# A four-layer graph network on one core: edge cells of 256 sources by 128 targets in place of 128 by 256

## The chip, the cores and the metric

The kernel runs on one core of one Trainium2 chip. The metric is the time of the whole program on the device in microseconds (us), as the median of several runs. Besides, one execution was taken by the hardware profiler; its trace is what the rows below come from. The engines are PE (TensorE: matmuls; PEld is its weight loads), DVE (VectorE), ACT (ScalarE), POOL (GpSimd) and SP (SyncE, whose queue, SPq, issues most transfers).

## The reference

3125 nodes with 128 features, 100,000 edges sorted by target, 32 relation types. Sources are uniform; targets are drawn as 3125 u² with u uniform, so low targets have many more edges. Four pre-norm residual layers:

```python
h = relu(layernorm(x)); x = x + L0(h)  # spectral-norm GCN, weight sigmoid(edge_weight), self loops
h = relu(layernorm(x)); x = x + L1(h)  # relu(sum_e norm_e * (h[src] @ W_rel[type]) + bias + h @ loop_weight)
h = relu(layernorm(x)); x = x + L2(h)  # prelu(sum at src of edge_weight * (h @ W.T)[dst] + bias)
h = relu(layernorm(x)); x = x + L3(h)  # GCN, norm, silu, then GAT of two heads, norm, silu
```

## The kernel before

All of it is one program of stages, each a block in which the five engines run lists of their own and wait on semaphores.

A **cell** is the set of edges with sources in one tile of 128 nodes and targets in one window of 256 (W = 256). There are 25 source tiles (NT) and 13 target windows (NW), so 325 cells (CELLS), numbered window by window. The edges are sorted into cells. A **dense block** is 128 sorted edges (784 with padding: DENSE); a **chunk** is the part of a dense block that lies in one cell (1120 with padding: T). A chunk is turned into one-hot matrices on DVE, and sums over its edges are matmuls on PE.

- `prepare`, `sort_edges`: fields of the edges, a histogram by cell, prefix sums (a scan over the 25 source tiles), then 784 indirect stores by POOL, each of 128 records, to their sorted places.
- `chunk_tables`: per chunk, on the chip, the offsets that PE reads as registers: source tile (TILE), target column (COLUMN), accumulation bank (BANK), eviction slot (SLOT) and others. It splits the node table into three bf16 parts.
- `pass_zero` (layer 0): 140 batches of eight chunks. Of four chunks, PE gathers the rows with a bf16 one-hot of the sources (`oh_src`, line 889) against the three parts (line 961), and ACT copies them out (line 866); of the other four, POOL fetches the rows with one indirect transfer each (line 850). DVE builds the weighted one-hot of the targets, 256 wide (line 894), and PE adds rowsᵀ @ one-hot to transposed sums in PSUM (line 968). At the end ACT copies these (line 879), PE turns them back (line 1003), and DVE goes on (line 939).
- `relation_tables`: h @ W_rel for all 32 relations, written to HBM.
- `pass_one` (layer 1, and the matrices of the layers after): chunk by chunk, in pairs. POOL fetches dense blocks of relation rows into a ring of 32 (line 1161). DVE builds four one-hots per chunk (lines 1185 to 1188): targets, targets times relation weight (both f32, 256 wide), sources times edge weight (f32, 128), and sources (bf16, 128). PE makes the cell's count matrix (line 1253, sources by targets, bf16), its raw weight matrix (line 1256, targets by sources, two halves), and the layer's sums (line 1264, two halves of the window). When a cell's last chunk is done, ACT copies the counts and raw weights from one of five slots (SLOTS) of PSUM (line 1130), derives a penalty from the counts (line 1131) and clears the slot (line 1141). SP stores `cell` (256 KB, 2 KB a row) and `pen` (64 KB), lines 1109 and 1111. DVE waits before a pair for `slot_free`, `rows_ready` and for PE's sums of three pairs earlier.
- `layer2`: for each of the 25 source tiles, 1.7 MB of raw weights are loaded and summed against the table in 26 products (line 1371); two buffers.
- `gcn`: for each of the 13 windows, 3.2 MB of counts, and 25 products per target tile (line 1499); two buffers. An f32 product goes as two instructions on PE, as the rows show them.
- `gat`: counts and penalties are loaded by groups of target tiles and blocks of source tiles (line 1594, one transfer per window), ahead of their use.

Nothing orders the engines beside the semaphores and the order of each engine's list.

## Time and profile before

| | us |
|---|---|
| median of three runs (4431.5 to 4438.71) | 4438.6 |
| the profiled execution | 4430.59 |
| its span | 4428.9 |
| PE, DVE, POOL, ACT busy in the span | 3365.9, 3367.2, 2496.3, 1230.8 |

By stage, in us from the start of the span: preparation to 118, sort to 1165, tables to 1243, pass zero to 1973, its norm and the relation tables to 2215, pass one to 3468, its norm and layer 2's products to 3531, layer 2's sums to 3703, GCN to 3883, GAT to 4429. Busy time is the time in which an engine executes; the limit of a stage is read from who waits for whom in it, not from the largest busy time.

### The profile page before, as it was taken

How to read it: one execution, taken by the hardware profiler on the slowest of the kernel's cores; microseconds unless marked ns; L12 is line 12 of the kernel's file. 1: busy time of each engine (PE TensorE's matmuls, PEld its weight loads, DVE VectorE, ACT ScalarE, POOL GpSimd, SP SyncE). 2: the span in 40 equal slices, each digit the busy share in tenths (PEclk: the TensorE clock that was granted, in tenths of full speed). 3: DMA queues.
4: the chain of work that ended last, by engine and by line, in shares of the span. 5: the costliest groups of instructions: out<-in, count | busy, mean ns of one | idle time of the engine just before them, and what ended most of it. 6: DMA issues, size and time to landing. Idle time of an engine off the chain costs nothing. (4 is left out here: it accounts for less than half of the span.)

```text
span 4428.9 us, 86927 instructions
## 1 busy us (share of the span) xinstructions
PE 3365.9 (76%) x23859; PEld 2787.9 (63%) x23860; DVE 3367.2 (76%) x12194; ACT 1230.8 (28%) x2439; POOL 2496.3 (56%) x2323
## 2 busy tenths in 40 slices
PE   3545454544379999978888999999999688967885
PEld 2222222222257777763388999999998588957775
DVE  9888888888467776764388999999998522279996
ACT  0000000000011111113211233445556200158887
POOL 1577777777357777750077777666552000027886
PEclk9665555555579999998999999999999899989998
DMA  2000000000443333345622234444444277745542
GB/s 80 3 3 3 3 3 3 3 3 3 44 82 79 77 77 78 76 54 216 264 76 79 90 118 132 138 141 158 155 159 157 85 246 231 253 123 155 162 128 67
DMA packets 378864, 443.56 MB, mean 100 GB/s; under 512 B 77492, under 2 KB 309772, under 8 KB 374535
## 3 DMA queue, kind: packets, MB, share of 16 engines
q1 hardware_dynamic: 310535, 348.89, 24.7%
q0 software_dynamic: 68096, 91.43, 9.3%
q8 instruction: 163, 2.67, 0.3%
q14 instruction: 70, 0.57, 0.0%
HBM read 269.77 MB, written 170.34 MB: 99 GB/s over the span
## 5 line engine op out<-in xcount | busy, mean ns | idle before, releaser
L1161 POOL DMA_INDIRECT p_rows<-nodes,index x784 | 791.3, 1009 | 615.9 <-DMA p_releases<-releases 240.2
L397 POOL DMA_INDIRECT records<-stage,pos x784 | 779.0, 994 | 362.2 <-issue 238.1
L505 PE MATMUL rank_ps<-oh_cell,rest 128*128 128x328 bf16 x784 | 349.9, 448 | 501.6 <-DVE lin L440 500.3
L1256 PE MATMUL p_banks<-p_weighted_src,p_one_dst 128*128 128x128 f32 x4480 | 664.5, 277 | 0.0
L850 POOL DMA_INDIRECT p_fetched<-nodes,p_index x560 | 542.2, 968 | 178.4 <-issue 161.0
L1264 PE MATMUL p_banks<-p_rows,p_weighted_dst 128*128 x4480 | 611.1, 280 | 35.9 <-issue 34.8
L1256 PEld LDWEIGHTS p_banks<-p_weighted_src,p_one_dst 128*128 128x128 f32 x4480 | 600.2, 193 | 14.9
L1264 PEld LDWEIGHTS p_banks<-p_rows,p_weighted_dst 128*128 128x128 f32 x4480 | 553.1, 194 | 51.9 <-issue 50.3
L1885 POOL TENSOR_TENSOR hT<-hT,gat_cnt 128x1024 f32<-128x1024 f32 (+2 forms) x88 | 185.7, 2124 | 606.2 <-DVE hT L1780 606.1
L894 DVE TENSOR_SCALAR p_one_dst<-iota_f,p_stage 128x256 f32<-128x256 f32 x1120 | 379.5, 410 | 176.7 <-PE p_sums L968 176.5
L505 PEld LDWEIGHTS rank_ps<-oh_cell,rest 128*128 128x128 bf16 x784 | 103.7, 132 | 640.0 <-issue 571.7
L1185 DVE TENSOR_SCALAR p_one_dst<-iota_f,p_stage 128x256 f32<-128x256 f32 x1120 | 388.3, 347 | 100.5 <-PE p_banks L1264 39.5
L1186 DVE TENSOR_SCALAR p_weighted_dst<-iota_f,p_stage 128x256 f32<-128x256 f32 x1120 | 456.7, 408 | 0.0
L1130 ACT ACTIVATE p_cell<-p_banks 128x512 f32<-128x512 f32 x325 | 194.2, 598 | 751.5 <-PE p_banks L1256 741.3
L1187 DVE TENSOR_SCALAR p_weighted_src<-iota_f,p_stage 128x128 f32<-128x128 f32 x1120 | 377.2, 337 | 0.0
L507 PE MATMUL rank_ps<-oh_cell,tri 128*128 128x328 bf16 x784 | 359.6, 460 | 0.0
L1253 PE MATMUL p_banks<-p_one_dst,p_one_src 128*128 128x256 bf16 x1120 | 314.2, 281 | 57.0 <-DVE p_one_src L1188 40.1
L440 DVE CUSTOM_DVE_ANT_0 junk<-oh_cell,rank_ps 128x328 bf16<-128x328 bf16 x784 | 339.6, 485 | 2.9 <-PE rank_ps L507 2.5
L415 DVE TENSOR_SCALAR oh_cell<-iota_cell,stage 128x328 bf16<-128x328 f16 x784 | 199.7, 317 | 144.9 <-ACT stage L377 144.9
L377 ACT ACTIVATE stage<-edge 128x112 f32 (+1 forms) x98 | 28.7, 296 | 974.4 <-DMA records<-stage,pos 968.2
L968 PE MATMUL p_sums<-p_one_dst,p_fetched 128*128 128x256 f32 x1120 | 272.5, 386 | 29.5 <-DMA p_fetched<-nodes,p_index 29.0
L1188 DVE TENSOR_SCALAR p_one_src<-iota_w,p_stage 128x128 bf16<-128x128 bf16 x1120 | 293.1, 262 | 0.0
(361 smaller groups left out, 6079.0 us busy)
## 6 DMA issues: line engine op xcount, KB each, us to landing
cells<-p_cell SPq DMA_DIRECT2D x325, 256.0 KB
nodes<-rt_y SPq DMA_DIRECT2D x25, 2048.0 KB, 6.3
l_adj<-cells SPq DMA_DIRECT2D x25, 1664.0 KB, 6.8
gcn_cnt<-cells SPq DMA_DIRECT2D x13, 3200.0 KB, 11.8
gat_cnt<-cells SPq DMA_DIRECT2D x60, 640.0 KB, 5.8
pen<-p_pen SPq DMA_DIRECT2D x325, 64.0 KB
gat_pen<-pen SPq DMA_DIRECT2D x60, 320.0 KB, 6.4
p_srcs<-src_rows SPq DMA_DIRECT2D x140, 128.0 KB, 3.0
```

What stands on the lines that cost most here:

```text
L397: nc.gpsimd.indirect_dma_start(D["records"][:, :], bass.IndirectOffsetOnAxis(ap=pos[b][:, k:k + 1], axis=0), stage[:, b, k, 0:NR], None).t ...
L440: last = nc.vector.tensor_tensor_reduce(out=junk[:, k, :], in0=oh[:, q % NG, k, :], in1=acc[k][:, :], scale=1.0, scalar=0.0, op0=ALU.mult, ...
L505: nc.tensor.matmul(acc[k][:, :], M["rest"][0:P, 0:P], oh[:, (q - 1) % NG, k, :], start=False, stop=True, skip_group_check=True)
L507: last = nc.tensor.matmul(acc[k][:, :], M["tri"][0:P, 0:P], oh[:, q % NG, k, :], start=False, stop=True, skip_group_check=True)
L850: nc.gpsimd.indirect_dma_start(fetched[:, n % NB, k, :], None, D["nodes0"][:, :], bass.IndirectOffsetOnAxis(ap=index[:, at:at + 1], axis=0 ...
L894: ins = nc.vector.tensor_scalar(od[:, b % 2, k, :], M["iota_f"][:, :], stage[:, b, k, D_LOC:D_LOC + 1], stage[:, b, k, W_SIG:W_SIG + 1], A ...
L1161: nc.gpsimd.indirect_dma_start(rows[:, k % RING, :], None, D["nodes1"][:, :], bass.IndirectOffsetOnAxis(ap=M["index"][:, k:k + 1], axis=0) ...
L1185: nc.vector.tensor_scalar(od[:, j, k, :], M["iota_f"][:, :], f(D_LOC), None, ALU.is_equal)
L1186: nc.vector.tensor_scalar(ow[:, j, k, :], M["iota_f"][:, :], f(D_LOC), f(W_REL), ALU.is_equal, ALU.mult)
L1187: nc.vector.tensor_scalar(os[:, j, k, :], M["iota_f"][:, 0:P], f(S_LOC), f(W_RAW), ALU.is_equal, ALU.mult)
L1256: ins = nc.tensor.matmul(banks[:, bass.ds(slots[k] + (SUMS + W + half * P), P)], od[:, j, k, half * P:half * P + P], os[:, j, k, :], start ...
L1264: ins = nc.tensor.matmul(banks[:, bass.ds(sums[k] + half * F, F)], ow[:, j, k, half * P:half * P + P], rows_flat[:, bass.ds(at[k] * (F // ...
```

## The change

Cells become 256 sources by 128 targets: 25 target tiles by 13 source windows, 325 again, numbered target tile by target tile. All follows from that:

- `prepare` and `chunk_tables` use the new widths; an edge's target tile is already at hand, so three operations over all edges go, and the scan runs over 13 columns. The parts get a 26th tile of zeros.
- `pass_zero`: two source one-hots per gathered chunk group, six gather products per chunk in place of three. The one-hot of the targets is 128 wide and is the stationary operand, so sums are by target tile and not transposed; the copies and transposes at the end go.
- `pass_one`: per chunk a plain one-hot of 128 targets and one of 256 sources, both f32; per pair one tensor_tensor multiplies the target one-hots by both weights (raw and relation). PE reads both operands of the counts as the upper halves of the f32 numbers, in two products of 128 columns; the raw weights are one product of 256 columns, the sums one.
- the stores: counts and penalties go to tables in which a source tile's rows have all targets side by side (512 B and 256 B a row), raw weights to a table of their own (1 KB a row); three transfers per cell in place of two.
- `layer2` reads 13 source windows of 3.2 MB, 25 products per tile; `gcn`'s last window has one tile; `gat` loads a block of counts or penalties in one transfer.

```diff
-(S_LOC, D_LOC, W_SIG, W_RAW, W_REL, SRC, SRC_REL, DST, CELL, D_LO, D_HI, W_A, W_B, W_C, NF) = range(15)
+(S_LOC, D_LOC, W_SIG, W_RAW, W_REL, SRC, SRC_REL, DST, CELL, D_HI, W_A, W_B, W_C, NF) = range(14)
...
-        D["cells"] = dram("cells", [CELLS, P, 2 * W], F32)
-        D["pen"] = dram("pen", [CELLS, P, W], BF16)
+        D["counts"] = dram("counts", [2 * NW, P, NW * W], F32)
+        D["raw"] = dram("raw", [CELLS, P, W], F32)
+        D["pen"] = dram("pen", [2 * NW, P, NW * W], BF16)
...
-            while step < NT:
+            while step < NW:
...
-            link(nc.vector.tensor_scalar(ti[:, :], dst[:, :], P - 1, None, ALU.bitwise_and))
-            link(nc.vector.tensor_copy(edge[:, :, D_LO], ti[:, :]))
-            link(nc.vector.tensor_scalar(ti[:, :], dst[:, :], 7, None, ALU.arith_shift_right))
-            link(nc.vector.tensor_copy(edge[:, :, D_HI], ti[:, :]))
+            link(nc.vector.tensor_copy(edge[:, :, D_HI], dbf[:, :]))
...
+            nc.vector.memset(parts[:, :, NT:2 * NW, :], 0.0)
...
# pass_zero
-                nc.vector.tensor_scalar(oh_src[:, b % 2, :], srcs[:, b, :], iota_p[:, 0:1], None,
-                                        ALU.is_equal).then_inc(src_ready, 1)
+                for half in range(2):
+                    ins = nc.vector.tensor_scalar(oh_src[:, b % 2, half, :], srcs[:, b, :], iota_p[:, half:half + 1], None,
+                                                  ALU.is_equal)
+                ins.then_inc(src_ready, 1)
...
-                    for part in range(3):
-                        ins = nc.tensor.matmul(r_ps[:, k, :], oh_src[:, b % 2, k * P:k * P + P],
-                                               parts[:, bass.ds(tiles[k] + part * NT * F, F)],
-                                               start=(part == 0), stop=(part == 2))
+                    for half in range(2):
+                        for part in range(3):
+                            ins = nc.tensor.matmul(r_ps[:, k, :], oh_src[:, b % 2, half, k * P:k * P + P],
+                                                   parts[:, bass.ds(tiles[k] + (part * 2 * NW + half) * F, F)],
+                                                   start=(half + part == 0), stop=(half == 1 and part == 2))
...
-                return nc.tensor.matmul(sums[:, bass.ds(col, W)], row, od[:, b % 2, k, :], start=False, stop=True,
+                return nc.tensor.matmul(sums[:, bass.ds(col, F)], od[:, b % 2, k, :], row, start=False, stop=True,
...
-            for n in range(NTB):
-                pe.wait_ge(sums_out, n + 1)
-                for t in range(TB * n, min(TB * n + TB, NT)):
-                    ins = nc.tensor.transpose(sums[:, t * F:t * F + F], sumsT[:, t * P:t * P + P], M["ident"][:, :])
-            ins.then_inc(turned, 1)
...
# pass_one: SP
+            for c in range(CELLS):
+                d, u = divmod(c, NW)
+                k = c % SLOTS
+                place = lambda t: t[2 * u:2 * u + 2, :, d * P:d * P + P].rearrange("h p w -> p h w")
+                halves = lambda t: t.rearrange("p (h w) -> p h w", h=2)
+                sp.wait_ge(cells_out, 2 * c + 2)
+                sp.dma_start(place(D["counts"]), halves(cell[:, k, 0:W])).then_inc(written[k], 16)
+                sp.dma_start(place(D["pen"]), halves(pen[:, k, :])).then_inc(written[k], 16)
+                sp.dma_start(D["raw"][c], cell[:, k, W:2 * W]).then_inc(written[k], 16)
...
# pass_one: DVE
                 for k in range(2):
-                    f = lambda n: stage[:, b, 2 * j + k, n:n + 1]
-                    nc.vector.tensor_scalar(od[:, j, k, :], M["iota_f"][:, :], f(D_LOC), None, ALU.is_equal)
-                    nc.vector.tensor_scalar(ow[:, j, k, :], M["iota_f"][:, :], f(D_LOC), f(W_REL), ALU.is_equal, ALU.mult)
-                    nc.vector.tensor_scalar(os[:, j, k, :], M["iota_f"][:, 0:P], f(S_LOC), f(W_RAW), ALU.is_equal, ALU.mult)
-                    ins = nc.vector.tensor_scalar(ob[:, j, k, :], M["iota_w"][:, 0:P], f(S_LOC), None, ALU.is_equal)
-                ins.then_inc(oh_ready, 1)
+                    ins = nc.vector.tensor_scalar(od[:, j, k, :], M["iota_f"][:, 0:P], f(k, D_LOC), None, ALU.is_equal)
+                ins.then_inc(dst_made, 1)
+                for k in range(2):
+                    nc.vector.tensor_scalar(os[:, j, k, :], M["iota_f"][:, :], f(k, S_LOC), None, ALU.is_equal)
+                v.wait_ge(dst_made, pairs + 1)
+                both = stage[:, b, 2 * j:2 * j + 2, W_RAW:W_REL + 1]
+                nc.vector.tensor_tensor(weighted[:, j, :, :, :], bcast(od[:, j, :, :].unsqueeze(2), [P, 2, 2, P]),
+                                        bcast(both.unsqueeze(3), [P, 2, 2, P]), ALU.mult).then_inc(oh_ready, 1)
...
# pass_one: PE
+                            short = lambda t: t.bitcast(BF16)[:, 1::2]
                             for half in range(2):
-                                ins = nc.tensor.matmul(banks[:, bass.ds(slots[k] + (SUMS + W + half * P), P)],
-                                                       od[:, j, k, half * P:half * P + P], os[:, j, k, :],
-                                                       start=False, stop=True, skip_group_check=True)
-                            ins.then_inc(built, 1)
+                                nc.tensor.matmul(banks[:, bass.ds(slots[k] + (SUMS + half * P), P)],
+                                                 short(os[:, j, k, half * P:half * P + P]), short(od[:, j, k, :]),
+                                                 start=False, stop=True, skip_group_check=True)
+                            nc.tensor.matmul(banks[:, bass.ds(slots[k] + (SUMS + W), W)], weighted[:, j, k, 0, :],
+                                             os[:, j, k, :], start=False, stop=True, skip_group_check=True).then_inc(built, 1)
...
+                            nc.tensor.matmul(banks[:, bass.ds(sums[k], F)], weighted[:, j, k, 1, :],
+                                             rows_flat[:, bass.ds(at[k] * (F // 64), F)],
+                                             start=False, stop=True, skip_group_check=True).then_inc(summed, 1)
...
# layer2: PE
+                for d in range(NT):
+                    last = nc.tensor.matmul(aps[half][:, :], adj[u % 2][:, d, half * P:half * P + P], tab[:, d, :],
+                                            start=(d == 0), stop=(d == NT - 1))
```

## Rows read from the trace of the kernel before

**Rows 1.** Busy time by stage: us, busy (instructions) per engine, PEclk, DMA, GB/s

```profile
118.00:1165.00 1047.00, 507.42 (x2361) 274.62 (x2361) 849.04 (x4118) 28.70 (x98) 779.01 (x784) 0.56 0.03 3
...
1243.00:1973.00 730.00, 678.24 (x3927) 540.94 (x3927) 507.86 (x1569) 119.51 (x281) 542.33 (x561) 0.98 0.38 79
...
2215.00:3468.00 1253.00, 1174.49 (x10057) 1138.34 (x10058) 1160.75 (x4619) 518.17 (x1030) 782.70 (x775) 0.98 0.40 127
...
3531.00:3703.00 172.00, 153.08 (x1300) 149.88 (x1300) 42.48 (x159) 9.41 (x25) 0.00 (x0) 0.98 0.69 228
```

**Rows 2.** POOL's groups in pass zero: busy, mean ns, idle before and its releasers

```profile
L850 POOL DMA_INDIRECT p_fetched<-nodes,p_index x560 | 542.2, 968 | 178.4 <-issue 161.0 <-PE p_sums L968 9.4 <-DMA nodes<-nodes 8.0
```

**Rows 3.** Timeline of pass zero, PE: start, duration, line

```profile
1602.35 0.83 PE L961 MATMUL p_r_ps<-parts,p_oh_src 128*128 x12
...
1603.02 1.95 PE L968 MATMUL p_sums<-p_one_dst,p_rows 128*128 128x256 f32 x8
...
1604.80 1.89 PE L968 MATMUL p_sums<-p_one_dst,p_fetched 128*128 128x256 f32 x8
```

**Rows 4.** Timeline of pass zero's end, ACT and DVE

```profile
1972.78 3.22 ACT L879 ACTIVATE hT<-p_sums 128x512 f32<-128x512 f32 x7 [12.34 <-PE p_sums L968]
...
1976.68 3.49 DVE L939 TENSOR_TENSOR hT<-p_sums,nodes 128x3200 f32<-128x3200 f32 x1 [14.71 <-PE p_sums L1003]
```

**Rows 5.** Pass one, POOL's fetches of line 1161 in a slice: busy (fetches), PEclk

```profile
2300.00:2350.00 50.00, 38.18 (x39) 1.00 0.26 78
```

**Rows 6.** Pass one, DVE's chunks of line 1185 in two slices: busy (chunks), PEclk

```profile
2850.00:2900.00 50.00, 17.03 (x49) 1.00 0.45 142
2900.00:2950.00 50.00, 14.89 (x42) 0.93 0.42 132
```

**Rows 7.** Timeline of pass one, DVE: the four one-hots of a chunk

```profile
3030.16 0.40 DVE L1186 TENSOR_SCALAR p_weighted_dst<-iota_f,p_stage 128x256 f32<-128x256 f32 x1
...
3030.48 0.33 DVE L1187 TENSOR_SCALAR p_weighted_src<-iota_f,p_stage 128x128 f32<-128x128 f32 x1
3030.74 0.33 DVE L1188 TENSOR_SCALAR p_one_src<-iota_w,p_stage 128x128 bf16<-128x128 bf16 x1
...
3030.90 0.34 DVE L1185 TENSOR_SCALAR p_one_dst<-iota_f,p_stage 128x256 f32<-128x256 f32 x1
```

**Rows 8.** Timeline of pass one, PE: the matmuls of a pair of chunks

```profile
3031.13 0.28 PE L1253 MATMUL p_banks<-p_one_dst,p_one_src 128*128 128x256 bf16 x1
...
3031.25 0.60 PE L1256 MATMUL p_banks<-p_weighted_src,p_one_dst 128*128 128x128 f32 x4
...
3032.25 1.06 PE L1264 MATMUL p_banks<-p_rows,p_weighted_dst 128*128 x8
...
3033.14 0.28 PE L1253 MATMUL p_banks<-p_one_dst,p_one_src 128*128 128x256 bf16 x1
```

**Rows 9.** Timeline of the GCN, DVE: two tensor_tensor operations

```profile
3776.61 1.23 DVE L1470 TENSOR_TENSOR gcn_xc<-h,vec 128x1024 f32<-128x1024 f32 x1 [3.25 <-ACT h L1438]
...
3880.28 0.56 DVE L1470 TENSOR_TENSOR gcn_xc<-h,vec 128x384 f32<-128x384 f32 x1 [1.33 <-ACT h L1438]
```

**Rows 10.** Timelines late in pass one (ACT) and in the GAT (SP)

```profile
3417.56 0.60 ACT L1130 ACTIVATE p_cell<-p_banks 128x512 f32<-128x512 f32 x1
...
3419.17 0.60 ACT L1130 ACTIVATE p_cell<-p_banks 128x512 f32<-128x512 f32 x1
...
4105.27 0.94 SPq L1594 DMA_DIRECT2D gat_cnt<-cells  x2
```

**Rows 11.** DMA queue, 2900 to 3400 and 4000 to 4300: packets, MB, share

```profile
q1 hardware_dynamic: 51840, 59.01, 34.1%
...
q1 hardware_dynamic: 54496, 44.05, 48.3%
```

**Rows 12.** Timeline of layer 2's sums, PE

```profile
3668.10 12.28 PE L1371 MATMUL l_aps<-l_tab,l_adj 128*128 128x128 f32 x104 [0.98 <-DMA l_adj<-cells]
```

**Rows 13.** Timeline of the GCN's sums, PE

```profile
3818.95 22.59 PE L1499 MATMUL gcn_aps<-gcn_tab,gcn_cnt 128*128 128x128 f32 x200 [0.80 <-DMA gcn_cnt<-cells]
...
3865.67 11.43 PE L1499 MATMUL gcn_aps<-gcn_tab,gcn_cnt 128*128 128x128 f32 x100 [0.64 <-DMA gcn_cnt<-cells]
```

More of the change, by code:

```diff
@@ L29 @@
 FULL16 = FULL // 16 * 16
-PAD_SRC, PAD_DST = 0, NW * W
+PAD_SRC, PAD_DST = 0, NT * P
 KS = 4
@@ L334, in _ @@
             for k in range(KS):
-                last = nc.tensor.matmul(acc[k][:, :], M["zeros"][:, 0:NW], M["zeros"][:, 0:NT], start=True, stop=True)
+                last = nc.tensor.matmul(acc[k][:, :], M["zeros"][:, 0:NT], M["zeros"][:, 0:NW], start=True, stop=True)
             last.then_inc(hist_used, 2)
@@ L875, in _ @@
             body(LOOPS - 1, True)
-            act.wait_ge(summed, BATCHES + LEAD)
-            for n in range(NTB):
-                end = min(512 * n + 512, NT * F)
-                nc.scalar.activation(sumsT[:, 512 * n:end], sums[:, 512 * n:end], ACT.Copy).then_inc(sums_out, 1)
             root_of_variance(nc, act, M["var_ready"], M["std_ready"], M["stats"], 2)
@@ L1230, in _ @@
             ins.then_inc(summed, LEAD)
-            for t in range(2):
-                own = SUMS + 512 * t + t * P
-                nc.tensor.matmul(banks[:, own:own + P], M["identb"][:, :], M["identb"][:, :], start=False, stop=True,
-                                 skip_group_check=True)
+            nc.tensor.matmul(banks[:, SUMS:SUMS + P], M["identb"][:, :], M["identb"][:, :], start=False, stop=True,
+                             skip_group_check=True)
             pe.wait_ge(tables_in, 96)
@@ L1302, in _ @@
             sp.dma_start(w[:, :], A["L2_gnn_W"][:, :]).then_inc(w_in, 16)
[L1303 to L1312 removed]
+            for u in range(NW):
+                if u >= 2:
+                    sp.wait_ge(summed, 2 * u - 2)
+                sp.dma_start(adj[u % 2][:, :, :], raw[u]).then_inc(in_[u % 2], 16)
+            for b in range(2):
+                sp.wait_ge(in_[b], 16 * ((NW + 1 - b) // 2))
         @block.scalar
@@ L1494, in _, with window_sum @@
             pe.wait_ge(pr_taken, NT)
-            def window_sum(b):
-                for h in range(2):
+            def window_sum(b, tiles=2):
+                for h in range(tiles):
                     for t in range(NT):
@@ L1579, in gat @@
         row_turn = lambda g: turn_no[(1, g, 0, 0)]
-        parts_of = lambda g: [(k, min(W, tiles[g] * P - k * W)) for k in range(groups[g][1])]
-        arrived = {}
-        seen = [0] * RINGS
-        for b in range(NG * BLOCKS):
-            seen[b % RINGS] += 16 * len(parts_of(b // BLOCKS))
-            arrived[b] = seen[b % RINGS]
+        arrived = {b: 16 * (b // RINGS + 1) for b in range(NG * BLOCKS)}
         block = ctx.enter_context(nc.Block())
@@ L1592, in load_counts @@
                 g, k = divmod(b, BLOCKS)
-                for n, width in parts_of(g):
-                    sp.dma_start(cnt[:, b % RINGS, :, n * W:n * W + width],
-                                 cells[groups[g][0] + n][:, BLK * k:BLK * k + BLK, 0:width]).then_inc(cnt_in[b % RINGS], 16)
+                at, width = groups[g][0] * W, tiles[g] * P
+                sp.dma_start(cnt[:, b % RINGS, :, 0:width],
+                             counts[:, BLK * k:BLK * k + BLK, at:at + width]).then_inc(cnt_in[b % RINGS], 16)
             def load_penalties(b):
                 g, k = divmod(b, BLOCKS)
-                for n, width in parts_of(g):
-                    sp.dma_start(pen[:, b % RINGS, :, n * W:n * W + width],
-                                 pens[groups[g][0] + n][:, BLK * k:BLK * k + BLK, 0:width]).then_inc(pen_in[b % RINGS], 16)
+                at, width = groups[g][0] * W, tiles[g] * P
+                sp.dma_start(pen[:, b % RINGS, :, 0:width],
+                             pens[:, BLK * k:BLK * k + BLK, at:at + width]).then_inc(pen_in[b % RINGS], 16)
             def spread_rows(g):
```

206 lines of the change are left out of this document (83 added, 123 removed).

## The prediction

> **What bounds the kernel now.** I read the busy time of each engine stage by stage first [rows 1]; an average over the span hides that the limits differ. In the sort POOL is busy 779 of 1047 us, with an issue gap between its indirect stores; nothing in the change touches that. In pass zero POOL is the bound too: 560 fetches of 968 ns, 161 us of issue gaps, and only 9.4 us spent waiting for TensorE [rows 2]. That is 542 + 161 = 703 of 730 us, or (542 + 161)/140 = 5.02 us per batch of four fetches, although TensorE shows 678 us busy: a busy engine that the bound does not wait for. Pass one (1253 us) has no single bound, so I split it in time. Early, POOL starts 39 fetches in 50 us, 1.28 us each [rows 5]; a fetch brings one dense block of 128 edges. Later VectorE makes 49 chunks in 50 us, 1.02 us each, and 42 in a slice that holds a boundary of TensorE's loop [rows 6]. At that rate both VectorE (1.02 us of one-hots per chunk) and TensorE are full [rows 7, 8]. Layer 2's sums wait about a microsecond per pair of tiles for their loads [rows 12], and the GCN does the same [rows 13].
>
> **How chunks and blocks stand to each other.** Every cell adds one chunk to the dense blocks, because it begins a new one: 781 + 325 = 1106 in either layout, and 14 of padding, 1120. Targets are drawn as 3125u², so the first d tiles of 128 targets hold 100000·√(128d/3125) edges, 158√d blocks. Cells are thus full early and nearly empty late: POOL sets the pace first, chunks set it afterwards, and only the second part can gain.
> Before, a window of 256 has 25 cells. POOL is the slower while 1.28b > 1.02(b + 25), so b > 98 blocks: two windows, 316 blocks, 405 us. The other 1120 - 316 - 50 = 754 chunks cost 769 us. Together 1174 us, against 1253 seen: a residual of 79 us (start, loop boundaries, the nearly empty last window).
>
> **Pass one, a chunk after.** VectorE, from starts in the timeline [rows 7]: the plain f32 one-hot over 256 takes 1.02 - 0.32 - 0.26 - 0.16 = 0.28, the weighted over 256 0.32, the weighted over 128 0.26, the bf16 over 128 0.16. A chunk of the new kind has one plain one-hot over 128 (not seen; 0.20, by taking off the difference 0.32 - 0.26, bounds 0.16 and 0.26), one over 256 (0.28), and half of a multiply of two tensors of 512 elements per pair. That form is seen at 1024 (1.23) and 384 (0.56) [rows 9]: 0.67/640 = 1.05 ns per element and 0.16 fixed, so 0.69, and about 0.61 if it overlaps its neighbours as the one-hots do. Sum 0.20 + 0.28 + 0.31 + 0.01 for the stage copy = 0.80 (0.76 to 0.90). The multiply waits for its pair's two target one-hots, but two source one-hots stand between, 0.56 us of cover; without it some 0.1 us per pair would show.
> TensorE, from starts [rows 8]: the bf16 product of 256 columns takes 0.12, four f32 halves of 128 columns 0.44 (two pairs of products start 1.12 apart over two chunks), and the eight sums 3033.14 - 3032.25 = 0.89 us for two chunks: 0.11 per half. Nine instructions, 1.01. After: two 16-bit products of 128 columns whose stationary operand is read with a step of two elements, one f32 product of 256 columns (two halves of 0.22: eight of 256 columns start 1.78 apart in [rows 3]), one sum (two halves of 0.11). The stepped load is not seen. Pass zero's unstepped bf16 product of 128 columns goes at 0.67/12 = 0.056 [rows 3]; at worst it paces like an f32 half, 0.11. So 0.11 + 0.44 + 0.22 = 0.78, or 0.89. I take the fast one, since the stepped operand on the moving side already goes at 0.12 for 256 columns, full pace [rows 8].
> The larger of the two engines, with little slack between them, is c = 0.82 (bounds 0.79, 0.90).
> With c = 0.82 POOL is the slower while 1.28b > 0.82(b + 13), b > 23: twelve tiles, 548 blocks, 702 us; the rest, 1120 - 548 - 156 = 416 chunks, costs 341. Together 1044, 130 less. The residual falls as well: loop boundaries inside the POOL-bound part hide behind fetched blocks, and they now cover chunk 700, not 370, and the emptiest stretch has 13 cells, not 25. Against that, evictions come closer: ACT takes 1.61 us per cell back to back [rows 10], some 1.75 with a share of the tile's own copies, and a late cell lasts 416/169 × 0.82 = 2.0 us; so I take 60 of the 79, between 40 and 79. Stage: 1104, **-149** (-130 to -169).
> Each cell's store becomes three: SP's issues cost 0.47 each where two of 640 KB stand together [rows 10], so 1.4 us per cell. Its packets go from 256 to 672, of 488 B on average in place of 1280. Two stretches price a packet [rows 11]: 34.1% of 500 us on 16 engines for 51840 packets is 52.6 ns at 1138 B (59.01 MB), 48.3% of 300 us for 54496 is 42.5 ns at 808 B (44.05 MB). The slope is 0.031 ns a byte over 17.8 ns fixed, so 32.7 ns at 488 B and 672 × 32.7/16 = 1.4 us per cell, as an estimate; if no packet were cheaper, 672 × 52.6/16 = 2.2. I take 1.4, hidden behind the 2.0 us of a cell, and keep 2.2.
> The Trainium skill has a rule that speaks against this: its page DMA: Bandwidth & Descriptors, section Specifications, says that transfers under 512 B fall off line rate, since the engine reads, modifies and writes; the new penalty rows are 256 B. No row here isolates that size, so the trace neither agrees nor disagrees; by that rule the stores lean to the upper bound, and the time would be that of the eviction rival.
>
> **Pass zero.** The gather does both source halves, 24 products in place of 12, and the scatter swaps operands: 16 halves of 128 columns for 16 of 256. TensorE per batch: 12 × 0.056 + 16 × 0.22 = 4.2 before, 24 × 0.056 + 16 × 0.11 = 3.1 after. VectorE gets one more source one-hot (at most 4 × 0.16 = 0.64 us) and eight narrower ones (-8 × 0.06). Both lie behind POOL's 5.02, so **0**; were POOL free, it would be a gain. At the end the seven ACT copies and 25 transposes go: VectorE starts 3.9 us after the first copy did [rows 4], and the last four products halve, 0.9 at 0.22: **-5** (-4 to -6).
>
> **Layer 2 and the GCN.** Layer 2 loads 13 times 3.2 MB in place of 25 times 1.7, the same bytes, and drops the 26th product of every tile. It becomes the GCN's loop. A row of the GCN is 200 halves, 100 products, four tiles, and the row two on starts 3865.67 - 3818.95 = 46.7 us later, so 23.4 per row, its wait for the load included [rows 13]. Layer 2's row is 104 halves, two tiles, 12.3 us and a wait of 1.0 [rows 12]; at 13.3 the 12.5 pairs make 166 of its 172 us [rows 1], so some pairs waited longer. After: 6 × 23.4 + 5.7 = 146. Taking 170 for the sums alone, **-23** (bounds -15, from 13.0 per pair, and -27; the first two loads lie behind the layer norm). The GCN's last window loses its empty second tile: 11.43/2, **-6**. In the GAT each block's two loads become one; the same bytes, no wait on them now: **0**. Preparation loses three operations over 784 columns; [rows 9] price a float operation of that width at 0.16 + 0.82 = 0.98, so at most 3 us, and the tables gain wider reductions: **-2** (0 to -3).
>
> **Sum.** -149 - 5 - 23 - 6 - 2 = -185. The profiled execution took 4430.6, 8 under the median of the runs; 4430.6 - 185 = **4245 us**.
>
> **Rivals.** *Stepped weight load slow* (0.15): TensorE at c = 0.90. POOL then leads for seven tiles, 418 blocks, 535 us, and 1120 - 418 - 91 = 611 chunks cost 550: 1085, 41 more, some 10 of it given back by idler evictions: 4275. For: no row shows it. Against: the moving side's pace.
> By the Trainium skill, page TensorE: Matmul & The Clock Gate, section on weight-path perf modes, fast weight load covers 128 weights that are not FP32 at column steps up to 1,024 elements, so a step of two would stay fast; no run here shows that yet.
> *Evictions bind* (0.13): 169 late cells at 2.2 us of transfers are 372, 31 more than 341: 4275. It decides from 2.0 us per cell; the upper packet price speaks for it, the cheaper smaller packets [rows 11] against it.
> *Chunk not lighter* (0.08): the multiply at 0.92 us in place of 0.61 and the plain one-hot at its upper bound, 0.26 + 0.28 + 0.46, so c = 1.0. Three tiles, 274 blocks, 351 us, and 807 chunks at 1.0: 1158, 114 more: 4350.
> *Clock falls, slower* (0.06): TensorE would be busy 3.1 of 5.02 us in pass zero. In the sort it is busy 507 of 1047 and is granted 0.56 [rows 1], near the lower of its levels, 1.2 GHz. At that level a batch takes 6.2 us and 140 of them cost 165 more; pass one's chunk would be 1.56, and 1120 of these 1747, 640 over 1104. With pass zero at the low level throughout and pass one for a third, 4245 + 165 + 210 = 4620. It decides where the mean grant falls under 3.1/5.02 = 0.62. Against it: work at the low level fills the time again, and pass zero has 0.98 now.
> The forecast itself has 0.58 (4200 to 4270 on its own).
>
> **Range.** 4200 to 4315 leaves out the last two rivals (0.14) and some of the low tail. A measurement here tells about 0.2%, 9 us; only the clock rival and a share of mishaps end above: faster 0.92, same 0.02, slower 0.06.
>
> **What would show it.** Right: 39 fetches per 50 us until about chunk 700, then some 60 chunks per 50 us; stepped products 0.06 apart; layer 2's sums in about 147 us; no ACT copy at pass zero's end. Wrong: VectorE's or TensorE's waits late in pass one naming ACT or stores (evictions), products 0.11 apart (load), a grant under 0.7 in pass zero (clock).

## The result, and the profile after

The changed kernel takes 4358.3 us (median, 4355.1 to 4364.1) where the kernel before took 4438.7 beside it: ratio 0.982, interval 0.981 to 0.984. So it is faster by 80 us, or 1.8%; 185 us were forecast, and 4358 lies above the range. By stage, from the two profiled executions (spans 4428.9 and 4353.4, 75.5 apart; a stage is cut at the first instruction of the next):

| | before | after | measured | forecast |
|---|---|---|---|---|
| to pass zero's first fetch | 1251.1 | 1248.7 | -2 | -2 |
| pass zero, to VectorE's sum at its end | 725.6 | 792.7 | **+67** | -5 |
| norm, relation tables | 238.8 | 238.7 | 0 | 0 |
| pass one, to the start of the first product with the loop weight | 1256.7 | 1145.8 | **-111** | -149 |
| norm, layer 2's table | 58.8 | 59.3 | 0 | 0 |
| layer 2's sums | 174.6 | 151.5 | -23 | -23 |
| GCN and GAT | 723.4 | 716.7 | -7 | -6 |

Layer 2 and the GCN came out as forecast. The first line is too small to tell: up to pass zero's first fetch, runs with the same instructions there take 1240.8 to 1248.7 us. Pass zero and pass one make up the 110 us by which the profiles fall short of 185. The busy time by stage of the changed kernel, with the columns of [rows 1]:

```profile
118.00:1162.00 1044.00, 509.90 (x2358) 274.94 (x2356) 838.50 (x4117) 27.19 (x94) 783.11 (x784) 0.57 0.03 3
1240.00:2041.00 801.00, 715.25 (x5605) 576.24 (x5607) 467.68 (x1710) 104.21 (x280) 560.95 (x561) 0.97 0.36 73
2280.00:3426.00 1146.00, 1009.81 (x6721) 836.39 (x6721) 896.87 (x2939) 523.03 (x1061) 806.12 (x775) 0.95 0.50 139
3484.00:3632.00 148.00, 142.40 (x1253) 140.49 (x1253) 41.75 (x156) 9.42 (x25) 0.00 (x0) 1.00 0.78 250
```

TensorE's granted clock stayed near the upper of its two levels, 2.4 GHz: 0.97 in pass zero and 0.95 in pass one, where both had 0.98. The lowest slices of pass one (0.86 to 0.93) are its first 250 us, where POOL sets the pace; the slices from there to 3380 have 0.93 to 1.00. So the clock rival is out. Pass zero runs longer. TensorE is busy in it for 715 us in place of 678, in 5605 products in place of 3927; POOL is busy 19 us longer, VectorE and ACT less. The group of POOL's fetches there (columns of [rows 2]):

```profile
L847 POOL DMA_INDIRECT p_fetched<-nodes,p_index x560 | 560.8, 1001 | 228.8 <-issue 186.7 <-PE p_sums L964 33.8 <-DMA nodes<-nodes 8.0
```

561 + 187 us is still most of the stage, but POOL now waits 34 us for TensorE (9 before), its issue gaps are 26 us longer, and single fetches are 3% dearer. The timeline of TensorE says which of its parts grew (as [rows 3]):

```profile
1605.62 1.43 PE L964 MATMUL p_sums<-p_rows,p_one_dst 128*128 128x128 f32 x8
...
1607.27 1.15 PE L964 MATMUL p_sums<-p_fetched,p_one_dst 128*128 128x128 f32 x8 [0.22 <-issue]
...
1608.26 3.00 PE L957 MATMUL p_r_ps<-parts,p_oh_src 128*128 x24
```

The sums are halved as forecast. The 24 gather products take 3.0 us, 0.12 each, where the 12 of the first line of [rows 3] had taken 0.056 each. In the kernel before itself the same 12 take 0.83 us in one batch and 1.43 or 1.65 in another:

```profile
1642.36 0.83 PE L961 MATMUL p_r_ps<-parts,p_oh_src 128*128 x12
1646.54 1.43 PE L961 MATMUL p_r_ps<-parts,p_oh_src 128*128 x12
...
1678.04 1.65 PE L961 MATMUL p_r_ps<-parts,p_oh_src 128*128 x12 [0.46 <-DVE p_oh_src L889]
```

In 67 of the 140 batches before, they start under 0.065 us apart, in 65 over 0.1. The forecast took its price from a batch of the fast kind. A whole batch of the changed kernel lasts 5.3 to 5.6 us, by the starts of its last sums:

```profile
1640.11 1.15 PE L964 MATMUL p_sums<-p_fetched,p_one_dst 128*128 128x128 f32 x8 [0.42 <-issue]
...
1645.43 1.15 PE L964 MATMUL p_sums<-p_fetched,p_one_dst 128*128 128x128 f32 x8 [0.34 <-issue]
...
1651.05 1.15 PE L964 MATMUL p_sums<-p_fetched,p_one_dst 128*128 128x128 f32 x8 [0.45 <-issue]
```

At the end of the stage the copies and the transposes are gone, and VectorE starts right behind the last sums (2040.32 + 1.06), as [rows 4] had led to expect:

```profile
2040.32 1.06 PE L964 MATMUL p_sums<-p_fetched,p_one_dst 128*128 128x128 f32 x8
2041.41 3.49 DVE L934 TENSOR_TENSOR hT<-p_sums,nodes 128x3200 f32<-128x3200 f32 x1 [4.52 <-PE p_sums L964]
```

Pass one, POOL's fetches in an early and a late slice (as [rows 5]) and VectorE's chunks in two late ones (as [rows 6]):

```profile
2280.00:2330.00 50.00, 38.25 (x39) 0.88 0.24 66
...
3030.00:3080.00 50.00, 39.02 (x37) 1.00 0.67 184
```

```profile
3080.00:3130.00 50.00, 12.09 (x52) 0.97 0.60 166
3130.00:3180.00 50.00, 12.97 (x56) 1.00 0.69 193
```

Late slices make up to 56 chunks where 49 and 42 were made and 60 were forecast: 0.89 us at best, not 0.82. The work itself is priced well. VectorE (as [rows 7]) takes 0.39 + 0.54 + 0.60 = 1.53 us per pair, 0.77 per chunk (0.80 forecast). TensorE (as [rows 8]) has its two stepped products 0.11 apart from what follows, 0.056 each, so the rival of the slow weight load is out, and a pair of chunks takes 1.65, 0.82 per chunk (0.78 forecast):

```profile
3131.36 0.47 DVE L1177 TENSOR_SCALAR p_one_dst<-iota_f,p_stage 128x128 f32<-128x128 f32 x2
...
3131.75 0.62 DVE L1180 TENSOR_SCALAR p_one_src<-iota_f,p_stage 128x256 f32<-128x256 f32 x2
...
3132.29 0.67 DVE L1183 TENSOR_TENSOR p_weighted_dst<-p_one_dst,p_stage 128x512 f32<-128x512 f32 x1
...
3132.89 0.47 DVE L1177 TENSOR_SCALAR p_one_dst<-iota_f,p_stage 128x128 f32<-128x128 f32 x2
```

```profile
3130.71 0.28 PE L1247 MATMUL p_banks<-p_one_dst,p_one_src 128*128 128x128 bf16 x2
...
3130.82 0.66 PE L1250 MATMUL p_banks<-p_one_src,p_weighted_dst 128*128 128x256 f32 x2
...
3132.36 0.28 PE L1247 MATMUL p_banks<-p_one_dst,p_one_src 128*128 128x128 bf16 x2
```

What was priced only as a lump, in the residual of 60 us, are the waits between them. VectorE's waits over pass one, after and then before (releaser, total us, times, longest):

```profile
DVE p_one_dst L1177 <- POOLq L1159: 98.7, 32, 11.5
DVE p_one_dst L1177 <- PE p_banks L1255: 70.0, 50, 4.2
DVE p_one_dst L1177 <- issue: 46.1, 47, 1.4
DVE p_one_dst L1177 <- ACT p_banks L1134: 37.5, 33, 4.5
```

```profile
DVE p_one_dst L1185 <- PE p_banks L1264: 39.5, 19, 5.5
DVE p_one_dst L1185 <- POOLq L1167: 33.9, 15, 11.4
DVE p_one_dst L1185 <- ACT p_banks L1141: 17.7, 12, 5.1
DVE p_one_dst L1185 <- issue: 8.7, 12, 2.7
```

They grew from 100 to 253 us. 65 of the 153 more are POOL's, which is the binding by fetches that the forecast had; TensorE (+30), issue (+37) and ACT (+20) are not.

### The profile page after: what moved, and what is told of

Same layout as the page of the kernel before. It is cut to its first block and busy times, and to the rows that moved or that the text cites. A ratio compares the mean times of both kernels' runs of the same rounds, so it can differ in the third digit from the quotient of the medians.

```text
span 4353.4 us, 81263 instructions
## 1 busy us (share of the span) xinstructions
PE 3216.1 (74%) x22050; PEld 2502.4 (57%) x22054; DVE 3049.6 (70%) x10649; ACT 1215.1 (28%) x2458; POOL 2542.6 (58%) x2323
## 5 line engine op out<-in xcount | busy, mean ns | idle before, releaser
L1250 PE MATMUL p_banks<-p_one_src,p_weighted_dst 128*128 128x256 f32 x2240 | 734.6, 422 | 0.0
L889 DVE TENSOR_SCALAR p_one_dst<-iota_f,p_stage 128x128 f32<-128x128 f32 x1120 | 300.7, 359 | 294.4 <-PE p_sums L964 294.4
L1177 DVE TENSOR_SCALAR p_one_dst<-iota_f,p_stage 128x128 f32<-128x128 f32 x1120 | 268.9, 284 | 253.7 <-POOLq L1159 98.7
L957 PE MATMUL p_r_ps<-parts,p_oh_src 128*128 x3360 | 409.7, 229 | 38.0 <-issue 19.7
L1255 PE MATMUL p_banks<-p_rows,p_weighted_dst 128*128 x2240 | 363.4, 286 | 60.3 <-issue 59.7
L1247 PE MATMUL p_banks<-p_one_dst,p_one_src 128*128 128x128 bf16 x2240 | 323.2, 225 | 88.8 <-DVE p_weighted_dst L1183 81.4
L957 PEld LDWEIGHTS p_r_ps<-parts,p_oh_src 128*128 128x128 bf16 x3360 | 310.7, 96 | 134.2 <-issue 43.9
L1183 DVE TENSOR_TENSOR p_weighted_dst<-p_one_dst,p_stage 128x512 f32<-128x512 f32 x560 | 383.6, 685 | 0.0
L1123 ACT ACTIVATE p_cell<-p_banks 128x512 f32<-128x512 f32 x325 | 194.0, 597 | 637.3 <-PE p_banks L1250 629.6
L1250 PEld LDWEIGHTS p_banks<-p_one_src,p_weighted_dst 128*128 128x128 f32 x2240 | 350.6, 197 | 2.0
L1180 DVE TENSOR_SCALAR p_one_src<-iota_f,p_stage 128x256 f32<-128x256 f32 x1120 | 351.7, 354 | 0.0
L1247 PEld LDWEIGHTS p_banks<-p_one_dst,p_one_src 128*128 128x128 bf16 x2240 | 226.4, 101 | 192.1 <-issue 104.6
```

The costliest lines, as they stand in the source:

```text
L957: ins = nc.tensor.matmul(r_ps[:, k, :], oh_src[:, b % 2, half, k * P:k * P + P], parts[:, bass.ds(tiles[k] + (part * 2 * NW + half) * F, F ...
L1180: nc.vector.tensor_scalar(os[:, j, k, :], M["iota_f"][:, :], f(k, S_LOC), None, ALU.is_equal)
L1183: nc.vector.tensor_tensor(weighted[:, j, :, :, :], bcast(od[:, j, :, :].unsqueeze(2), [P, 2, 2, P]), bcast(both.unsqueeze(3), [P, 2, 2, P] ...
L1247: nc.tensor.matmul(banks[:, bass.ds(slots[k] + (SUMS + half * P), P)], short(os[:, j, k, half * P:half * P + P]), short(od[:, j, k, :]), s ...
L1250: nc.tensor.matmul(banks[:, bass.ds(slots[k] + (SUMS + W), W)], weighted[:, j, k, 0, :], os[:, j, k, :], start=False, stop=True, skip_grou ...
L1255: nc.tensor.matmul(banks[:, bass.ds(sums[k], F)], weighted[:, j, k, 1, :], rows_flat[:, bass.ds(at[k] * (F // 64), F)], start=False, stop= ...
```

## The experiments

Each kernel ran beside the kernel before on the same chip; "ratio" is to that. The changed kernel itself stands at 0.982. Stage times are from each run's own profile.

**Pass zero: what makes 24 products cost 3 us.** *Fixed rows.* The gather reads fixed tiles: this leaves out the choice of the tile by a register. Everything else is the same:

```diff
-  parts[:, bass.ds(tiles[k] + (part * 2 * NW + half) * F, F)],
+  parts[:, (part * 2 * NW + half) * F:(part * 2 * NW + half) * F + F],
```

> The changed kernel, with pass zero's gather reading each part's first two tiles at fixed addresses in place of the tile that a register names (so it gathers wrong rows; counts of products, loads and waits are the same). Theory: in the changed kernel pass zero is bound by TensorE, since its 24 bf16 products per batch start 0.12 us apart and not 0.056, as long as each takes its address from a register. Then here they start 0.056 apart, a batch falls to POOL's 5.0 us, pass zero from 792 to about 726 us and the time from 4358 to about 4291. Rival A: any bf16 product with its weight load has to be paced at 0.12 when many follow each other, whatever its address: no change, 4358. Rival B: VectorE or POOL holds the batch: no change either.

Measured 4284.3, ratio 0.966 (0.965 to 0.968); pass zero 722.4 us. TensorE's timeline:

```profile
1641.99 1.50 PE L957 MATMUL p_r_ps<-parts,p_oh_src 128*128 128x128 bf16 x24
1643.33 1.11 PE L964 MATMUL p_sums<-p_rows,p_one_dst 128*128 128x128 f32 x8
```

The same 24 products now stand 1.34 us before what follows, 0.056 each. So the price of 0.12 hangs on the register in the address, and rivals A and B fall. The first lines of the two pages say what goes with it, the changed kernel's and then this one's:

```profile
span 4353.4 us, 81263 instructions
```

```profile
span 4276.1 us, 77903 instructions
```

The 3360 instructions of difference are 140 × 24. The traces name them: FUSED_REGOPS of the gather's line, one ahead of each product, 3360 in the changed kernel and none here. Averaged over a batch they start 0.125 to 0.137 us apart in the changed kernel and 0.124 to 0.141 in the kernel before, so a run of products cannot go faster for long than its register arithmetic. What hides this is a lead of the sequencer. In the kernel before, in all 63 batches in which the first of these instructions starts 0.9 us or more ahead of the first product, the 12 products go at 0.056; in the 66 with a lead under 0.5 us they go at 0.095 to 0.138. At 1642.36 the lead is 1.25 us, at 1646.54 it is 0.28. In the changed kernel half of the batches have 0.41 or less.

*One half.* The gather over the lower half of the sources alone, 12 products (`for half in range(1)`):

> The changed kernel, with the gather of pass zero over the lower half of the sources alone: 12 products per batch in place of 24 (it leaves out the rows of the upper half); both one-hots are still built. Theory (TensorE binds by the number of gather products, at 0.12 us each): TensorE's batch falls by 1.4 us to about 4, POOL binds again at 5.0, pass zero falls to about 726 us and the time to about 4291. Rival (VectorE's second one-hot, or POOL's dearer fetches, 1001 ns against 968 before, hold the batch): pass zero stays above 770 us and the time above 4335.

Measured 4290.2, ratio 0.968 (0.966 to 0.969); pass zero 722.9 us, and the mean fetch is back at 971 ns. VectorE still builds both one-hots, so it is not VectorE: the number of register-addressed products sets the batch.

*f32 gather.* This one leaves nothing out:

```diff
-                M["parts"] = sb("parts", [P, 3, 2 * NW, F], BF16, split)
+                M["parts"] = sb("parts", [P, 1, 2 * NW, F], F32, split)
...
-        oh_src = sb("oh_src", [P, 2, 2, QUAD * P], BF16)
+        oh_src = sb("oh_src", [P, 2, 2, QUAD * P], F32)
...
-                        for part in range(3):
+                        for part in range(1):
```

> The changed kernel, with the gather of pass zero in f32: one product per source half and chunk against the f32 table, 8 products per batch in place of 24, and the four operations that split the table gone. Theory (instructions, not columns, set the gather's price): 8 products at 0.22 are 1.8 us in place of 2.9, a batch is POOL's 5.0, pass zero falls by about 66 us, the tables by about 9: 4283. Rival (columns set the price, 0.056 per 128 bf16 columns and 0.11 per half of an f32 product): 1.8 in place of 1.3 us, pass zero no shorter than in the changed kernel, 4350 or more.

Measured 4293.6, ratio 0.969 (0.967 to 0.971); pass zero 737.3. Eight f32 products take 1.8 us in place of 3.0. The 11 us by which pass zero stays above its 726 are in the fetches, 996 ns on average against 970 with fixed rows; why these are dearer was not tried.

**Pass one: who holds the chunk.** Four profiles whose pass one is the same code (the changed kernel and the three above) have it at 1143.3 to 1150.1 us; a smaller difference than these 7 us says nothing. *Weights one by one.* The tensor_tensor goes:

```diff
-                nc.vector.tensor_tensor(weighted[:, j, :, :, :], ..., ALU.mult).then_inc(oh_ready, 1)
+                for k in range(2):
+                    for n in range(2):
+                        ins = nc.vector.tensor_scalar(weighted[:, j, k, n, :], M["iota_f"][:, 0:P], f(k, D_LOC), f(k, W_RAW + n),
+                                                      ALU.is_equal, ALU.mult)
+                ins.then_inc(oh_ready, 1)
```

> The changed kernel, with the tensor_tensor of pass one that weighs both target one-hots replaced by four weighted one-hots per pair (0.26 us each). Theory: a fetch of POOL that falls together with the tensor_tensor takes 1.22 us in place of 0.95, which makes the mean fetch of pass one 1039 ns against 1009 before. Then here the mean falls back to about 1009 ns and POOL makes 39 fetches per 50 us as long as it sets the pace; VectorE's chunk goes to 1.0 us, so late slices make about 48 chunks per 50 us and the time is about 4358 + 50 = 4410. Rival: the three stores per cell slow the fetches: the mean stays near 1039 ns. Second rival: the operations are hidden and the time stays at 4358.

Measured 4411.3, ratio 0.994 (0.993 to 0.996); pass one 1201 us. The fetches of pass one, in the changed kernel and then here (count | busy, mean ns):

```profile
L1153 POOL DMA_INDIRECT p_rows<-nodes,index x784 | 814.9, 1039 | 512.3 <-DMA p_releases<-releases 238.1 <-issue 217.8 <-PE p_banks L1255 46.9
```

```profile
L1153 POOL DMA_INDIRECT p_rows<-nodes,index x784 | 798.2, 1018 | 581.6 <-DMA p_releases<-releases 238.8 <-issue 222.4 <-PE p_banks L1256 116.4
```

Two thirds of the 30 ns go with the tensor_tensor, 17 us of POOL's time in all: real, but small beside the 55 us that the operation saves.

*No fetches*, in the changed kernel and in the kernel before; the sums of layer 1 are then of zeros:

```diff
-            for n in range(BATCHES):
-                fetch(n)
-                if n:
-                    landed(n - 1)
-            landed(BATCHES - 1)
+            nc.gpsimd.memset(rows[:, :, :], 0.0).then_inc(rows_clear, 1)
+            pool.wait_ge(rows_clear, 1)
+            for n in range(BATCHES):
+                pool.sem_inc(rows_ready, 1)
```

> The changed kernel with pass one's 784 fetches left out: the ring of rows is cleared once and all its turns are announced at the start, so layer 1's sums are of zeros; everything else runs. It measures the chunk by itself. By the prediction's chunk of 0.82 us pass one would take 1120 x 0.82 and some 45 for boundaries and the end, 960 us in place of 1146, and the time would be 4358 - 185 = 4173. By the present account, a chunk of about 0.93 with its stalls: 1040 to 1080 us, 4250 to 4290.

> The kernel before with the same fetches left out. By its chunk of 1.02 us, 1142 and some 45: 1190 us in place of 1257, so 4438 - 67 = 4370. If the chunk of before has hidden stalls too: more than 1220 us.

Measured 4244.7 (0.958, 0.957 to 0.960) and 4378.2 (0.989, 0.987 to 0.990). Pass one takes 1043.9 us after and 1214.4 before, 0.93 and 1.08 us per chunk with all stops. So the chunk of before has stops as well, over the 1.02 us of its work: 1214.4 lies between the 1190 expected without hidden ones and the 1220 expected with them. The chunks became 170 us cheaper, and the fetches, which cost 42 us on top of them before, cost 102 now: there the gain meets POOL, as forecast, only from a dearer chunk.

*Second register load*, written as eight registers at the head of each batch by TensorE's sequencer, not used:

> The changed kernel, with a second load of eight registers by TensorE's sequencer at the head of each batch of pass one (read from the plan and not used). Theory: late in pass one a chunk takes 0.94 us and not the 0.82 of the products alone, since the load of the next batch's 24 registers stops the sequencer 0.5 to 1.2 us per eight chunks and the shorter products no longer cover it. Then a second load costs another 0.5 to 0.7 us per batch wherever TensorE has no slack, about half of the 140 batches: 4358 + 35 to 60 = 4400 or so, and PE's issue gaps double. Rival: the gaps belong to waits that the load only stands beside, and the sequencer has slack: no change, 4358 within 10.

Measured 4352.8, ratio 0.983 (0.981 to 0.985); pass one 1144.8. This run tests nothing, because the second load is not in it:

```profile
span 4345.9 us, 81266 instructions
```

The changed kernel has 81263, and both traces have 281 loads of registers by TensorE, none at the new place; 140 more should be there. The three instructions more are matmul records. So the run is the changed kernel once again, and neither the theory nor its rival is touched.

*Eight pairs*: buffers for eight pairs of one-hots, and `summed ... - 14` in place of `- 6`, with the fetches and without:

> The changed kernel with one-hots for eight pairs in place of four, so that VectorE may run seven pairs ahead of TensorE and not three. Theory b: VectorE's waits for TensorE (70 us in pass one) fall to a third, and TensorE rides over VectorE's own stops: 15 to 40 us less, 4318 to 4343. Theory a: the waits for TensorE stand for others; within 8 of 4358.

> The same eight pairs with pass one's fetches left out (sums of zeros). Theory b: against 4245 with four pairs and no fetches, 50 to 100 us less (TensorE's 0.82 per chunk would be 918 us of pass one, 1040 now): 4150 to 4195. Theory a: 4235 or more.

Measured 4352.3, 0.983 (0.982 to 0.985), and 4230.5, 0.956 (0.955 to 0.958). Pass one: 1146.2 and 1032.4, against 1145.8 and 1043.9 with four pairs. Theory b falls: a longer lead of VectorE is worth nothing with the fetches and 12 us without them. In the second run, with nothing of POOL and with VectorE ahead, TensorE's weight loads show what is left of the chunk (start, duration):

```profile
2504.08 0.63 PEld L1254 LDWEIGHTS p_banks<-p_rows,p_weighted_dst 128*128 128x128 f32 x4
...
2505.72 0.63 PEld L1254 LDWEIGHTS p_banks<-p_rows,p_weighted_dst 128*128 128x128 f32 x4
...
2507.37 0.63 PEld L1254 LDWEIGHTS p_banks<-p_rows,p_weighted_dst 128*128 128x128 f32 x4
...
2509.66 0.30 PEld L1254 LDWEIGHTS p_banks<-p_rows,p_weighted_dst 128*128 128x128 f32 x2 [0.67 <-issue]
```

Three starts follow each other by 1.64, the fourth comes after 2.29: the step that is 0.65 longer is where the list holds the load of 24 registers for the next batch. The trace has this TENSOR_LOAD from 2507.65 to 2509.48, and the sums behind it in the list begin at 2509.66. Not every batch loses that much: by the starts of all pairs in this run, this step is longer than 1.645 us by 61 us in sum, in the run with four pairs and no fetches by 69, and in the kernel before without fetches longer than its 2.01 by 35.

*Earlier loads.* VectorE's four registers per batch are loaded ahead of the wait inside the last pair, not behind the pair:

```diff
+                following = then() if then else None
                 v.wait_ge(dst_made, pairs + 1)
```

> The changed kernel with VectorE's registers for the next batch loaded ahead of the wait inside the last pair of a batch, with four one-hots issued and not yet done, and not behind the pair (for three batches of four). Theory a: the load of four registers takes about 1.4 us and lay bare because only the multiply covered it; here 1.1 us of one-hots cover it, the idle time put down to issue falls from 46 to 20 us or less, and the time by 8 to 20: 4338 to 4350. Theory b (lead over TensorE): the place of the load doesn't matter: within 5 of 4358.

Measured 4341.4, ratio 0.981 (0.979 to 0.983), so by the time alone not apart from 0.982; the profile has pass one at 1135.6 us, 10 less, and VectorE's idle time put down to issue at 21 us in place of 46. Theory a holds as far as its lower end.

*Turns by four batches*: 16 registers in one load in place of four times four.

> The changed kernel with VectorE's registers for the waits of pass one loaded 16 at a time for four batches, in place of four at a time for each: 35 loads for 140. Theory: VectorE's idle time put down to issue (46 us in 47 places, against 5 before) is its sequencer's load, which shorter one-hots no longer cover; a third of it remains, pass one falls by 15 to 30 us: 4330 to 4343. Rival: another wait (TensorE, POOL, ACT) takes the place of each: within 5 us of 4358.

Measured 4392.8, ratio 0.992 (0.990 to 0.993): slower by 40 us; pass one 1185.2. VectorE's waits put down to issue:

```profile
DVE p_one_dst L1177 <- issue: 56.8, 13, 5.8
```

The longest is 5.8 us where loads of four had 1.4, and one lump of it outlasts the three pairs (4.9 us) that VectorE is ahead. The theory fails: fewer loads made a worse wait. The trace shows where the time goes. One such load begins at 2504.21; its TENSOR_LOAD takes 1.34 us, and behind it stand a FUSED_REGOPS and a SEQ_ASSERT for each of the 16 registers, 0.275 us a register, until 2510.00. TensorE's load, for which the kernel gives `skip_runtime_bounds_check_because`, has none of these. So most of the price looks to be the check of each value's range; a load by VectorE without it was not tried.

*One long list* of TensorE for pass one (`SPAN = 140`):

> The changed kernel, with TensorE's list of pass one written out for all 140 batches in place of a loop of seven turns of 20. Theory: at each turn TensorE stands for about 4 us, of which the three late ones are not covered by fetched blocks, and the early ones let POOL's ring fill: gain 10 to 20 us, 4340. Rival: a list written out has to be fetched once from memory and costs as much: no change, or slower.

Measured 4343.5, ratio 0.981 (0.978 to 0.983), not apart from 0.982 by the time alone; pass one 1130.5 in the profile, 15 less. *No penalty store:*

> The changed kernel without the stores of the penalties (the table is set to zero during the sort, so the last layer computes without them): two stores and 416 packets per cell in place of three and 672, none under 512 bytes. Rival of the prediction (evictions bind the late cells): pass one falls by 20 us or more, 4335 or less. Theory (TensorE's sequencer and POOL set pass one's pace, the stores are hidden): within 8 us of 4358.

Measured 4348.7, ratio 0.981 (0.979 to 0.984); pass one 1144.3, 1.5 less, which is within the 7 us above. The rival of the evictions falls as it was put, by transfers: in the changed kernel ACT's idle time in pass one is put down to TensorE (629.6 us in 242 cells), none of it to a store. What VectorE's 37.5 us of waits for ACT are worth was not tried.

**Joined.** *f32 gather and one list:*

> The f32 gather and the list of pass one written out, together. If both gains stand by themselves: 4294 less 10 to 20, 4275 to 4285. If the long list brings nothing: 4294.

Measured 4278.5, ratio 0.966 (0.964 to 0.968): pass zero 731.0, pass one 1132.1; both gains stand in the profile. *With the 16-register load as well:*

> The f32 gather, pass one's list for TensorE written out and VectorE's registers loaded for four batches, together. If the third edit is worth 15 to 30 us: ratio to the kernel before 0.960 to 0.963, 4260 or so. If it is worth nothing: 0.966, as without it.

Measured 4324.8, ratio 0.977 (0.975 to 0.978); pass one 1174.4: its loss carries over. *With the earlier loads and the eight pairs instead:*

> The f32 gather, TensorE's list written out, the earlier loads and the eight pairs together. POOL's fetches alone (784 at 1.30) are 1019 us, so pass one can't fall below some 1050: if all add up, ratio 0.955 to 0.962 to the kernel before; if the lead and the loads bring nothing, 0.966.

Measured 4257.6, ratio 0.962 (0.961 to 0.964), the fastest of all: 169 us under the kernel before beside it. Pass one is 1112.8.

## Why the prediction was wrong, by its own steps

- *Pass zero* is the step that failed in sign: "24 × 0.056 + 16 × 0.11 = 3.1", behind POOL's 5.02. The 0.056 came from the first line of [rows 3], a batch in which the sequencer was 1.25 us ahead with its register arithmetic when the 12 products began. Without that lead a run at register addresses goes at 0.12: 24 are 2.9 us, and with 16 halves and the gaps the batch is 5.3 to 5.6 us, over POOL's. The change doubled the products and halved the columns in front of them, and the lead left to it is 0.4 us. Fixed addresses show that it is the register; half the products show that VectorE's second one-hot does not hold the batch. With the gather out of the way (fixed rows, one half) pass zero is 3 us shorter than before, where -5 was forecast. A look at two batches more in the trace of before would have shown 1.43 and 1.65.
- The Trainium skill, page TensorE: Matmul & The Clock Gate, section "Wait — 56ns, not 53.3ns?", gives some 62 ns per matmul as the bound where the hardware does not decode it and the sequencer's own code does. With fixed addresses the products here go at 0.056 us, faster than that bound, so it does not explain the 0.12 of the same products.
- *Pass one, TensorE's and VectorE's work* was sized well: 0.82 and 0.77 against 0.78 and 0.80, the tensor_tensor 0.60 against 0.61, the stepped load 0.056. The Trainium skill's rule on column steps, cited in the prediction from the page TensorE: Matmul & The Clock Gate, section on weight-path perf modes, agrees with that 0.056 for a step of two.
- *The residual* is the term of pass one that was mis-sized: "so I take 60 of the 79", because it was to fall. With POOL's and the chunks' part as forecast, it came to 1145.8 - 1044 = 102 us. The runs without fetches show why it rose. Beyond 560 pairs at their own pace (2.01 us in [rows 8], 1.65 now), pass one takes 1214.4 - 1126 = 89 us before and 1043.9 - 924 = 120 after. Nearly all of this growth is in one step, the one with TensorE's load of 24 registers (35 us over the pace before, 69 after). The load itself lasts about as long in both, 1.73 and 1.86 us in the median, so a shorter chunk covers less of it. The turns of TensorE's loop were there before as well (27 and 30 us, by the starts of the pairs); 15 us came back when they were taken away, and 10 with VectorE's earlier loads.
- *"c = 0.82"* is thus right for the work, but not for a chunk with its stops: 0.93 without the fetches, and 1.08 before. With 0.93 the forecast's own formula has POOL leading while 1.30b > 0.93(b + 13), b > 33, for six tiles, 387 blocks, 503 us; the other 1120 - 387 - 78 = 655 chunks cost 609: 1112 and the start of 11.5 us, against 1145.8 measured. With 1.08 it has 223 blocks and 872 chunks before: 1227 and 11.4, against 1256.7. So the formula gives -115 where -111 was measured, and some 20 us in both kernels are not placed. A chunk with its stops fell by 0.15 us and not by 0.20. (By its own bound, b > 98, the prediction should have counted one window before and not two, the second having 93 blocks; that moves its sum by 1 us.)
- *Evictions*: their transfers are hidden, as forecast. The packets were cheaper than the estimate: 137456 of them at 48.1% of 480 us are 26.9 ns each late in pass one, at 476 B, where 32.7 were worked out for 488 B. Over some 200 cells these are 687 a cell, for 672.

```profile
q1 hardware_dynamic: 137456, 65.44, 48.1%
```

- *Layer 2 and GCN*: -23 and -7, as forecast. Of the rivals, the slow stepped load, the bound by evictions and the fallen clock are out. "Chunk not lighter" named 4350, near the 4358 measured, but by accident: it put the loss into VectorE's work, which was as forecast, and had none in pass zero.

How the 37 us of issue waits more, the 30 of TensorE and the 20 of ACT at VectorE share the loss among them is not settled: taking one of them away brought 0 to 15 us, perhaps since another stop then ends last.

## What to carry to other kernels

Read the price of a short instruction from several places of a trace, and from a long run of it: a group behind long instructions shows what the engine can do, not what its sequencer delivers. When an edit replaces columns by instructions, count instructions with register addresses by themselves. When a step gets shorter, price the stops beside its work (register loads, loop turns) again, since they do not shrink with it: one grew here from 35 to 69 us. And when an edit adds an instruction whose result nothing uses, look for it in the trace before reading the time.

## What was not expected of the hardware

- A bf16 product of 128 columns with its weight load costs 0.056 us at a fixed address and 0.12 in a run of 24 whose operand's address comes from a register, with one more instruction on TensorE's sequencer for each (81263 instructions against 77903). f32 products, two instructions of 0.11, hide this.
- VectorE's waits put down to a load of registers are up to 1.4 us for four registers and 5.8 for sixteen, of which 0.275 us per register stand behind the load itself. A load of 24 registers by TensorE's sequencer, with no SEQ_ASSERT behind it, took 1.83 us, of which 0.65 showed as a longer step.
- A turn of TensorE's loop over 20 batches leaves gaps of about 4 us (the longest of a run 3.7 to 4.8); written out for 140 batches, the list had no gap put down to issue over 1.6 us (pass one 15 us shorter).
- In the changed kernel a fetch of pass one that begins during a tensor_tensor takes 1.22 us in the median (292 of them), the others 0.95 (492); the mean falls by 21 ns when that operation is replaced.
